# Edge attention of a graph network: attributes as fp16 parts, sums kept in PSUM, q picked by a one-hot from GpSimd

## The diff under test

The attributes are scaled by a power of two and stored as two fp16 parts in 128 rows; their largest magnitude is taken during the second aggregation, and the splitting (16 pieces of 128 x 1664) is done inside the GRU stage. The weights become two fp16 parts in a short stage ahead of the edges. In the edge stage the attributes' product is then three fp16 matmuls per step (high weights, low weights, bias); the four steps of a group are summed into adjacent windows in PSUM, ahead of one add by VectorE and one copy by ScalarE; VectorE multiplies two or four steps in one instruction; the cutoff is multiplied into the score; VectorE makes the second one-hot, and ScalarE weighs it. The comparison that makes the one-hot for q moves from VectorE to GpSimd, ahead of the gathers of the same group. The ring of attribute tiles grows from 8 to 20 steps. Preparation stores the tables that this needs.

```diff
...
+                    if attr_peak:
+                        for piece in range(PEAK_PIECES // CHUNKS):
+                            dve.wait_ge(attr_in[piece % 2], j * (32 * PEAK_PIECES // CHUNKS) + (
+                                par * (PEAK_PIECES // CHUNKS // 2) + piece // 2 + 1) * 32)
+                            nc.vector.tensor_reduce(
+                                keep["attr_peaks"][:, bass.ds(j * (2 * PEAK_PIECES // CHUNKS) + par * (
+                                    PEAK_PIECES // CHUNKS) + piece, 1)], keep["attr_slots"][:, piece % 2, :], AX.X,
+                                ALU.max, apply_absolute_value=True).then_inc(attr_seen, 1)
...
+        def round_attr(act, i, piece):
+            act.wait_ge(attr_stored[piece], i * 64 + 1)
+            act.sem_inc(tick, 1)
+            act.wait_ge(attr_in[piece], i * 32 + 32)
+            act.sem_inc(tick, 1)
+            nc.scalar.activation(attr_high[:, piece, :], attr_raw[:, piece, :], ACT.Identity,
+                                 scale=keep["attr_scale"][:, 0:1]).then_inc(attr_rounded, 1)
+        def rest_of_attr(dve, i, piece):
+            dve.wait_ge(attr_rounded, i * PIECES + piece + 1)
+            nc.vector.scalar_tensor_tensor(attr_low[:, piece, :], attr_raw[:, piece, :], keep["attr_scale"][:, 0:1],
+                                           attr_high[:, piece, :], ALU.mult, ALU.subtract).then_inc(attr_split, 1)
...
+            def load_attr(i):
+                for piece in range(PIECES):
+                    for half in range(2):
+                        sp.dma_start(attr_raw[half * ATTR:(half + 1) * ATTR, piece, :],
+                                     io["attr_t"][:, attr_columns(i * PIECES + piece, half)]).then_inc(attr_in[piece], 16)
+            def store_attr(i):
+                for piece in range(PIECES):
+                    sp.wait_ge(attr_split, i * PIECES + piece + 1)
+                    sp.sem_inc(tick, 1)
+                    for part, of in enumerate((attr_high, attr_low)):
+                        for half in range(2):
+                            sp.dma_start(io["attr_parts"][part * ATTR:(part + 1) * ATTR, attr_columns(
+                                i * PIECES + piece, half)], of[half * ATTR:(half + 1) * ATTR, piece, :]).then_inc(
+                                attr_stored[piece], 16)
...
+            load_attr(0)
+            with sp.Fori(1, ROUNDS - 1) as i:
+                next_round(i)
+                store_attr(i - 1)
+                load_attr(i)
+            next_round(ROUNDS - 1)
+            store_attr(ROUNDS - 2)
...
                 tanhs(i)
+                round_attr(act, i, 0)
                 for k in range(2, SLOTS):
                     copy_turned(i + 1, k)
+                    round_attr(act, i, k - 1)
...
+                own(nc.vector.tensor_scalar(w_high[:, :], w[:, :], w_scale[:, 0:1], None, ALU.mult))
+                own(nc.vector.scalar_tensor_tensor(w_low[:, :], w[:, :], w_scale[:, 0:1], w_high[:, :], ALU.mult,
+                                                   ALU.subtract))
+                own(nc.vector.tensor_scalar(bias[:, :], bias[:, :], w_scale[0:2, 0:1], None, ALU.mult))
+                own(nc.vector.tensor_copy(bias_high[:, :], bias[:, :]))
+                own(nc.vector.scalar_tensor_tensor(bias_parts[:, :], bias_high[:, :], less[:, 0:1], bias[:, :], ALU.mult,
+                                                   ALU.add))
+                for n in range(2, len(tiles)):
+                    low(n)
...
+            ps_d = sc.ps("ps_d", [P, G - 1, 512])
             ps_q = sc.ps("ps_q", [P, G // 2, 2, D])
-            ps_m = sc.ps("ps_m", [P, G // 2, 2, D])
-            gathered, attr_in, dst_in = sc.sems("gathered", U), sc.sems("attr_in", U // 2), sc.sems("dst_in", 2)
-            (consts, set_up, sources, spotted, distanced, hots, multiplied, q_picked, picks, activated, paired, scored,
-             weighted, messaged, scattered, added, stored, tick) = (sc.sem(n) for n in (
-                 "consts", "set_up", "sources", "spotted", "distanced", "hots", "multiplied", "q_picked", "picks",
-                 "activated", "paired", "scored", "weighted", "messaged", "scattered", "added", "stored", "tick"))
+            ps_m = sc.ps("ps_m", [P, G + 2, D])
...
+                def pick_places(g, m):
+                    pool.wait_ge(q_picked, g * 2 + 2 * m + 2)
+                    pool.sem_inc(tick, 1)
+                    pool.wait_ge(dst_in[m % 2], g * 8 + m // 2 * 16 + 16)
+                    pool.sem_inc(tick, 1)
+                    nc.gpsimd.tensor_scalar(pick[:, half_of(m), :], dst_all[:, half_of(m), :], keep["partition"][:, :],
+                                            None, ALU.is_equal).then_inc(picks, 1)
+                nc.gpsimd.memset(zero[:, :], 0.0).then_inc(set_up, 1)
+                nc.gpsimd.memset(total[:, 0, :], 0.0).then_inc(set_up, 1)
+                with pool.Fori(0, GROUPS // 2) as i:
+                    for m in range(2):
+                        pick_places(i * 2, m)
+                        pool.wait_ge(messaged, i * 2 + m + 1)
                         pool.sem_inc(tick, 1)
-                        nc.gpsimd.tensor_copy(src_now[:, half], src_row[:, bass.ds(i * U + n * G, G)]).then_inc(sources, 1)
-                        pool.wait_ge(sources, i * 2 + n + 1)
+                        nc.gpsimd.tensor_copy(src_now[:, half_of(m)],
+                                              src_row[:, bass.ds(i * U + m * G, G)]).then_inc(sources, 1)
+                        pool.wait_ge(sources, i * 2 + m + 1)
                         pool.sem_inc(tick, 1)
-                        for k in halves(n):
+                        for k in slots(m):
                             nc.gpsimd.indirect_dma_start(
                                 kv[:, k, :], None, io["kv"], bass.IndirectOffsetOnAxis(ap=src_now[:, k:k + 1], axis=0),
                                 bounds_check=NODES_P - 1).then_inc(gathered[k], 16)
...
+                def make(i, m, value):
+                    g = i * BODY
+                    base = window_of(value)
+                    pe.wait_ge(paired, g * 2 + 2 * m + 2)
                     pe.sem_inc(tick, 1)
+                    pe.wait_ge(picks, g + m + 1)
+                    pe.sem_inc(tick, 1)
+                    for k in range(G):
+                        at = nc.s_assert_within(
+                            base + steps_on(value, k), 0, NODE_TILES - 1,
+                            skip_runtime_bounds_check_because="the chip counted these windows itself")
+                        for part in range(2):
+                            last = nc.tensor.matmul(
+                                ps_q[:, k // 2, k % 2, :], pick[:, m % 2 * G + k, :],
+                                q_parts[:, bass.ds(at, 1), part, :].rearrange("p a f -> p (a f)"),
+                                start=(part == 0), stop=(part == 1))
+                        if k % 2:
+                            last.then_inc(q_picked, 1)
+                    turn, slot = divmod(m, RING)
+                    pe.wait_ge(attr_in[slot], i * (BODY // RING * 16 * G) + (turn + 1) * (16 * G))
+                    pe.sem_inc(tick, 1)
+                    for k in range(G):
+                        pe.wait_ge(activated, g * G + m * G + (G if k == 0 else G + 1 if k == G - 1 else k + 1))
+                        pe.sem_inc(tick, 1)
+                        nc.tensor.matmul(ps_d[:, k % (G - 1), :], attr[:, slot * G + k, :], w_high[:, :], start=True, stop=False)
+                        nc.tensor.matmul(ps_d[:, k % (G - 1), :], attr[:, slot * G + k, :], w_low[:, :], start=False, stop=False)
+                        nc.tensor.matmul(ps_d[:, k % (G - 1), :], bias_row[:, :], bias_parts[:, :], start=False,
                                          stop=True).then_inc(multiplied, 1)
+                def scatter(g, m, value):
+                    pe.wait_ge(copied, g + m + 1)
                     pe.sem_inc(tick, 1)
+                    pe.wait_ge(messaged, g + m + 3)
                     pe.sem_inc(tick, 1)
+                    nc.tensor.matmul(ps_m[:, 0, :], zero[:, 0:P], zero[:, 0:D], start=True, stop=True)
+                    for b in (2, 4):
+                        nc.tensor.matmul(ps_m[:, b, 0:8], zero[:, 0:P], zero[:, 0:8], start=True, stop=True)
+                    for k in range(G):
+                        at = steps_on(value, k)
+                        pe.wait_ge(hots, g * G + m * G + k + 2 * G + 1)
                         pe.sem_inc(tick, 1)
+                        last = nc.tensor.matmul(ps_m[:, bass.ds(at, 1), :].rearrange("p a f -> p (a f)"),
+                                                hot[:, m % 2 * G + k, :], message[:, m % 2 * G + k, :], start=False,
+                                                stop=True, skip_group_check=True)
+                    last.then_inc(scattered, 1)
...
+                def gate(g, m):
+                    act.wait_ge(scored, g * G + m * G + G)
```

(129 more changed lines are left out.)

412 lines of the change are left out of this document (206 added, 206 removed).

## The program it belongs to

```python
x = _layernorm(x + gcn(x))             # two products with the adjacency
x = _layernorm(x + gru(x))
# third layer
x_norm = _layernorm(x, ln_g, ln_b)
q, k, v = x_norm @ Wq.T + bq, x_norm @ Wk.T + bk, x_norm @ Wv.T + bv
dk = silu(edge_attr @ Wdk.T + bdk)
dv = silu(edge_attr @ Wdv.T + bdv)
attn = sum(q[dst] * k[src] * dk, axis=1)
attn = silu(attn) * cosine_cutoff(edge_weight)
msg = v[src] * dv * attn[:, None]
agg = segment_sum(msg, dst, num_segments=3125)
x = _layernorm(x + x + agg @ Wo.T + bo)
x = _layernorm(x + gcn_norm(x))        # fourth layer
```

## The kernel as it stood

| what | value |
|---|---|
| median of 3 runs | 2386.19 us (2380.69 to 2389.29) |
| the profiled execution: its time, its span | 2390.31 us, 2388.7 us |
| PE busy | 1884.4 us, 79% |
| DVE busy | 1393.7 us, 58% |
| ACT busy | 936.4 us, 39% |
| POOL busy | 550.8 us, 23% |
| attribute product, 880 matmuls on PE | 444.8 us |
| gathers of k and v, 440 on POOL | 459.7 us |
| sums of messages, 880 matmuls on PE | 218.9 us |

### One profiled run, no edit

One profiled execution on the slowest core, in us unless ns is written; L12 is line 12 of the kernel. 1 busy time (PEld: TensorE's weight loads), 2 busy tenths in 40 slices (PEclk: granted clock), 3 DMA queues, 4 the chain that ended last, 5 costly groups with the idle time before them and its releaser, 6 DMA issues. The chain is left out here.

```text
span 2388.7 us, 45231 instructions
## 1 busy us (share of the span) xinstructions
PE 1884.4 (79%) x8943; PEld 1129.6 (47%) x8944; DVE 1393.7 (58%) x3768; ACT 936.4 (39%) x2303; POOL 550.8 (23%) x627
## 2 busy tenths in 40 slices
PE   4766666995996599798577999899898999765984
PEld 2444443553554355454344555555555555442553
DVE  8766775005203500177676888888888888753006
ACT  2155654000100100032016777778777777611000
POOL 1000000000000100000106555556555565410001
PEclk7556667997998799899798999999999999978997
DMA  2000001655104300322335666666666666585614
GB/s 87 4 1 0 0 0 55 197 157 182 54 21 126 115 22 29 102 88 66 98 118 155 183 177 175 176 173 179 180 176 180 172 182 176 155 283 154 204 51 141
DMA packets 227814, 286.32 MB, mean 120 GB/s; under 512 B 23848, under 2 KB 192112, under 8 KB 227763
## 3 DMA queue, kind: packets, MB, share of 16 engines
q1 hardware_dynamic: 186499, 147.61, 20.4%
q0 software_dynamic: 41280, 138.31, 19.6%
HBM read 224.80 MB, written 61.02 MB: 120 GB/s over the span
## 5 line engine op out<-in xcount | busy, mean ns | idle before, releaser
L1498 PE MATMUL edge_ps_d<-edge_w,edge_attr 65*128 65x512 f32 x880 | 444.8, 629 | 84.8 <-DMA edge_attr<-attr_t 83.4
L1477 POOL DMA_INDIRECT edge_kv<-kv,edge_src_now x440 | 459.7, 1045 | 201.1 <-issue 105.3
L814 PE MATMUL agg_sums<-first_adj,agg_parts 128*128 x2400 | 418.4, 337 | 54.7 <-DVE agg_parts L768 54.7
L814 PEld LDWEIGHTS agg_sums<-first_adj,agg_parts 128*128 128x128 f16 x2400 | 236.1, 99 | 237.8 <-issue 73.4
L1498 PEld LDWEIGHTS edge_ps_d<-edge_w,edge_attr 65*128 65x128 f32 x880 | 158.3, 198 | 233.0 <-issue 229.6
L1606 DVE SCALAR_TENSOR_TENSOR edge_prod<-edge_ps_q,all_q_scale,edge_kv 128x256 f32<-128x256 f32 x440 | 202.8, 478 | 99.8 <-DMA edge_kv<-kv,edge_src_now 96.9
L1549 ACT ACTIVATE edge_d_kv<-edge_ps_d 128x512 f32<-128x512 f32 x440 | 233.9, 600 | 38.5 <-PE edge_ps_d L1498 37.4
L1524 PE MATMUL edge_ps_m<-edge_message,edge_hot 128*128 128x256 f32 x880 | 218.9, 393 | 5.3 <-DVE edge_message L1619 5.3
L1524 PEld LDWEIGHTS edge_ps_m<-edge_message,edge_hot 128*128 128x128 f32 x880 | 175.0, 199 | 82.1 <-issue 61.7
L621 ACT ACTIVATE first_adj<-build_part 128x1200 f32 x136 | 159.3, 1171 | 120.5 <-PE build_part L654 98.4
L1629 DVE TENSOR_TENSOR edge_total<-edge_total,edge_ps_m 128x256 f32 x440 | 181.0, 411 | 26.3 <-PE edge_ps_m L1524 25.0
(11 more groups left out here) (268 smaller groups left out, 1983.9 us busy)
## 6 DMA issues: line engine op xcount, KB each, us to landing
adj_copy<-first_adj SPq DMA_DIRECT2D x8, 2500.0 KB, 9.9
second_adj<-adj_copy SPq DMA_DIRECT2D x6, 2500.0 KB, 10.0
edge_attr<-attr_t SPq DMA_DIRECT2D x440, 32.5 KB
edge_dst_all<-dst_place SPq DMA_DIRECT2D x110, 128.0 KB, 4.0
agg_t<-agg_staged SPq DMA_DIRECT2D x64, 200.0 KB, 1.9
agg_raw<-x SPq DMA_DIRECT2D x75, 128.0 KB, 2.1
gcn_agg<-agg_t SPq DMA_DIRECT2D x75, 128.0 KB, 2.1
edge_kv<-kv,edge_src_now POOLq DMA_INDIRECT x440, 4.6
```

Of the source, the lines that this page charges most:

```text
L814: last = nc.tensor.matmul(ps[:, par, h, 0:CHUNK], parts[:, s, part, h * P:(h + 1) * P], adj[:, s, bass.ds((j * 2 + par) * CHUNK, CHUNK)], ...
L1477: nc.gpsimd.indirect_dma_start(kv[:, k, :], None, io["kv"], bass.IndirectOffsetOnAxis(ap=src_now[:, k:k + 1], axis=0), bounds_check=NODES_ ...
L1498: nc.tensor.matmul(ps_d[:, k % G, :], attr[:, k, :], w[:, :], start=True, stop=True).then_inc(multiplied, 1)
```

## Expected

The prediction took GpSimd's queue to become the edge stage's bound, 22 us less, with 40 us added outside it: 2386 - 22 + 40, about 2405 us, range 2320 to 2465; chances faster 0.34, same 0.10, slower 0.56.

## On the chip

The kernel now needs 9.9% more time.

The kernel takes 2618.86 us, the median of four runs (2617.99 to 2632.65), against 2385.98 us: 1.099 times as long, 95% interval 1.096 to 1.103. The profiled execution took 2632.65 us, the longest of the four, 14 us over their median; its span is 2630.7 us against 2388.7 us, 242.0 us more.

What follows compares the result with a forecast made beforehand.

Steps and rivals of the forecast that it cites:

- GpSimd becomes the bound: Edge stage: the comparison, 0.5 to 1.2 us plus 0.2 us waits, makes GpSimd's cycle 6.9 to 7.6 us; group 7.2, 22 us less.
- The rest of that queue: Edge stage: GpSimd's index copies and gathers without waits for messages, its own floor, about 6.2 us a group.
- TensorE is lightened: Edge stage: fp16 products of attributes lighten TensorE (PE); no separate size given, most of the gain elsewhere staying unused.
- the loop from gather to message to the next gather: Edge stage before: GpSimd reuses buffer halves only after VectorE made the messages of two groups earlier; a group takes 7.40 us.
- The GRU stage hides part of its traffic, 30 us more: GRU stage: 27 MB more, 123 us of transfers in some 125 us; ScalarE's rounding waits ahead of copies; 30 us more.
- Peak and split, 10 us: Outside the edge stage: taking the attributes' peak and splitting the weights adds 10 us.

## Looking back

### Why the prediction was wrong

The main cause of the 233 us: the changed kernel loses 151 us in the edge stage: 104 of them in every group alike, because the comparison that makes q's one-hot takes 1.59 us a group (median; 1.68 on the mean) in the queue in which GpSimd issues the gathers, and 48 where the rebuilt stage stops at the ends of its loops; and it loses 80 us in the GRU stage, whose rounds wait for the transfers of the attributes, 27 MB more. With the comparison alone moved back to VectorE a group takes 7.26 us between loop ends instead of 8.35 (7.40 before), the copies span 879 us instead of 957 (806 before), and the kernel takes 2552.6 us instead of 2618.9; with the transfers alone taken out of the rounds the GRU stage takes 141 us instead of 219 (139 before).

**GpSimd becomes the bound: right in mechanism, mis-sized.** The prediction put the comparison at 0.5 to 1.2 us, from a memset and a select, and a group at 7.2 us. It took 1.59 us where VectorE does it in 0.35, and a group took 8.35 us between loop ends. With half of its columns the comparison fell by 0.52 us on the mean and the group by 0.56, so between loop ends GpSimd's queue sets the time. The rest of that queue, which the prediction kept at 6.2 us, grew as well: the four gathers of a group took 0.42 us more (1.149 instead of 1.045 us each). A memset that reads nothing (525 ns for the same width) says little about a comparison, and the range drawn round it was a guess. The Trainium skill, page "GPSIMD Engine Reference", section "Engine selection", calls GpSimd about two times slower than VectorE for elementwise work with two inputs and roughly at line rate with one. This case does not agree: with one fp16 input tensor and one scalar it is 1.587 against 0.348 us, 4.6 times.

**TensorE is lightened: wrong.** Three fp16 products per step took the place of one fp32 product in two halves, and zeroing matmuls were added; per group TensorE is busy 183.77 / 200 x 7.40 = 6.8 us before and 173.65 / 200 x 8.78 = 7.6 us after, and the attributes' product alone rose from 444.8 to 548.3 us. VectorE did get lighter, 6.2 to 4.9 us by the same sum, and it bought little: with the comparison back on VectorE a group takes 7.26 us between loop ends, against 7.40 before, and GpSimd again waits 195 us for the messages that free its buffers. What sets these 7.26 us is not shown: it may be the loop from gather to message to the next gather, as the prediction read the kernel before, or TensorE, which is then busy 97% of a stretch at full clock, against 90% before.

**Loop ends: missing.** The prediction counted work inside a group only. At the jump back of its bodies of ten groups the changed kernel's VectorE and then ScalarE stand for some 6 us each, which cost 48 us in the profiled stage, and 16 and 25 us in two other runs with the same edge code. With the comparison moved to VectorE the nine jumps back cost 77 us; with bodies of 22 groups besides, the long intervals moved to every 22nd group, and three jumps back cost 49 us; with bodies of two, 1.9 us at every second group. That they belong to the loop ends is shown by where they stand. Of what they consist is not settled. Loads of values into the registers of three engines take 1.8 us in sum with bodies of two, as much as an end costs there, but 3.4 us with bodies of ten and the comparison on VectorE, where a jump back costs 8.6. TensorE's clock may be a further part: it fell to its lower level in all nine long intervals of the changed kernel (granted 0.62 to 0.74 over them), but with the comparison on VectorE the one jump back at full clock took 14.0 us, and the eight others 14.0 to 17.5. With long bodies the instruction queue's packets go from 21 to 120, and that code is fetched again at each jump is argued from that alone.

**The GRU stage hides part of its traffic, 30 us more: mis-sized, 80.** The sum of bytes was about right; the step that failed is that 123 us of transfers would mostly run under 125 us of work. Loads need the buffers that the split frees, the stores come first, the next round's rows come behind them in the same queue, and ScalarE rounds ahead of copies that TensorE needs: three times in the stage 6.8 MB move in one burst of nearly 30 us, with the DMA engines full and all engines idle for 20 us of it, and TensorE's three waits for rows there sum to 75 us. Issuing the same bytes from another queue in six pieces took 13 us off the stage and moved the wait from the rows to the attributes. Without the transfers the rounding and splitting cost 2.7 us. As the Trainium skill says on the page "DMA: Bandwidth & Descriptors", section "Queues, rings and completion order", the DMA engines take turns between queues. The trace is in keeping with it: with the attributes in the other queue TensorE's wait for rows fell from 88.3 to 13.5 us; but the rows were then also issued without waiting for the split, and no run tells the two apart.

**Peak and split, 10 us: nearly right.** The stretches that hold them grew by 4.5 and 9.9 us. The miss of 214 us is 173 in the edge stage (151 more instead of 22 less) and 50 in the GRU stage, less small parts and the profiled run being slower than the median.

### What to carry to other kernels

Before work goes to an engine that looks idle, find what that engine's queue already does in the loop that closes the stage: GpSimd was busy 59% of the edge stage here, but its 6.2 us of serial issuing in a 7.4 us group left room for 1.2 us, not 1.6. Add up what a change does to the fullest engine before counting on relief: here TensorE, busy 184 of 200 us in the edge stage before, got more matmuls, and VectorE's relief bought 0.14 us a group. Transfers hide under a stage only if their buffers let them start early; where they cannot, as in the GRU stage here, a burst adds most of its time.

### What was not expected of the hardware

A one-input fp16 comparison of 128 x 512 took GpSimd 1.587 us and VectorE 0.348 us; of 128 x 256, 1.034 us, so by an estimate from these two, taking the time as linear in the width, some 0.48 us do not depend on it. Gathers in the same queue also grew, from 1.045 to 1.149 us each on the mean, and fell to 1.065 us with the comparison on VectorE. With loops of two groups and the comparison on VectorE, TensorE's granted clock fell to its lower level, 1.2 of 2.4 GHz (granted 0.50 in one such stretch, 1.00 just before it, with TensorE busy 87% of the time), in every sixteenth group for some 10 us (matmuls of 0.60 to 0.63 us instead of 0.38); each fall cost its group about 4 us, 13.3 us across a loop end instead of 9.3.
